# Cross-attention queries: all eight tiles prepared ahead of the loop and read in place

## The edit

All eight tiles are prepared in the first block, in turn, with two buffers for the normalised tile, its rest and the stack of terms. The statistics are taken of all eight tiles at once, ahead of the first. GpSimd splits the keys of batch 0, as it does for the others, and from the third tile on makes the last query term. `q_stackT` is now ordered batch, head, row, and the scores take their weights from it at an address worked out from the unit. The slots, their transfers and the tasks in the loop are gone; the loop of each engine is one loop and not two.

```diff
-        qslot = [sb(f"qslot{i}", [STACK, 2, P], BF16) for i in range(SLOTS)]
+        qcols = q_stackT[:].rearrange("p b h s -> p (b h s)")
...
-                    last = nc.tensor.matmul(sc_flat[:, lo:hi], qslot[s][:, h, :], kslot[s][:, lo:hi],
+                    last = nc.tensor.matmul(sc_flat[:, lo:hi], qcols[:, bass.ds(i * 2 * P + h * P, P)], kslot[s][:, lo:hi],
                                             start=True, stop=True)
...
             @block.gpsimd
             def _(pool):
+                load_ctx(pool, 0)
...
+                for part in range(K_PARTS):
+                    split(pool, carrier, 0, part)
+                    if part in (0, 3, 5):
+                        store_part(pool, 0, part // 2)
                 load_ctx(pool, 1)
+                for t in range(LATE_THIRD, PAIRS):
+                    pool.wait_ge(q2_ready, t + 1)
+                    nc.gpsimd.tensor_tensor(q_stack[:, t % 2, :, 5, :], third_of(t), q_stack[:, t % 2, :, 3, :],
+                                            ALU.subtract).then_inc(q3_pool, 1)
...
             @block.vector
...
+                for t in range(PAIRS):
+                    if t % 2 == 0:
+                        dve.wait_ge(x_in[t // 2], 16)
+                    last = v.bn_stats(bn[:, t, :], X[:, t, :])
+                link(last)
...
+                for t in range(PAIRS):
+                    s = t % 2
+                    qn, rn = xq[:, s, :], xr[:, s, :]
...
+                    link(v.tensor_scalar(qn, X[:, t, :], mv[:, t, 0:1], rstd[:, t:t + 1], ALU.subtract, ALU.mult))
+                    if t >= 2:
+                        dve.wait_ge(tr_ready, 4 * (t - 1))
+                    v.tensor_copy(q_stack[:, s, :, 0, :], qs).then_inc(q1_ready, 1)
+                    dve.wait_ge(q1_ready, t + 1)
+                    if t >= LATE_THIRD + 2:
+                        dve.wait_ge(q3_pool, t - LATE_THIRD - 1)
+                    link(v.tensor_tensor(rs, qs, q_stack[:, s, :, 0, :], ALU.subtract))
+                    v.tensor_copy(q_stack[:, s, :, 3, :], rs).then_inc(q2_ready, 1)
+                    if t < LATE_THIRD:
+                        dve.wait_ge(q2_ready, t + 1)
+                        v.tensor_tensor(q_stack[:, s, :, 5, :], rs, q_stack[:, s, :, 3, :],
+                                        ALU.subtract).then_inc(q3_ready, 1)
+                    if t >= 1:
+                        evac(t - 1)
+                evac(PAIRS - 1)
...
             @block.scalar
...
+                for t in range(PAIRS):
+                    act.wait_ge(q1_ready, t + 1)
+                    for term in (1, 2):
+                        nc.scalar.copy(q_stack[:, t % 2, :, term, :], q_stack[:, t % 2, :, 0, :]).then_inc(copy_act, 1)
+                    act.wait_ge(q2_ready, t + 1)
+                    nc.scalar.copy(q_stack[:, t % 2, :, 4, :], q_stack[:, t % 2, :, 3, :]).then_inc(copy_act, 1)
+                    if t >= 1:
+                        evac(t - 1)
+                evac(PAIRS - 1)
...
         @block.tensor    # the loop
-                if task is not None:
-                    turn_queries(task, pair if known(k - 3) else None)
                 if k % 2 == 0 and known(k - 1):
                     turn(i - 1, k - 1, range(TAIL, CHUNKS))
-                if task is not None:
-                    pe.wait_ge(q_evac, task - QUARTERS + 1)
                 if k % 2 == 0 and known(k - 3):
                     back(pair)
```

More of the change, by code:

```diff
@@ L1074, in split @@
             if part == 0:
-                wait_count(pool, k_stored, 48 * (b - 1))
-                pool.wait_ge(k_in, 16 * b)
+                wait_count(pool, k_stored, 48 * b)
+                pool.wait_ge(k_in, 16 * b + 16)
                 carry_wait(pool, carrier)
@@ L1104, in phase_cross_attention, with load @@
         pv_done = sem("pv_done")
-        q_evac = sem("q_evac")
+        qcols = q_stackT[:].rearrange("p b h s -> p (b h s)")
         kp = kparts.rearrange("b q (g d) t -> b g q d t", d=HD)
[L1108 to L1124, removed]
+        def load(sp, b, g, j, first, parts_in=None):
             i = b * KV_HEADS + g
-            if b > 0:
-                sp.wait_ge(k_stored, 48 * b)
+            if parts_in is not None:
+                sp.wait_ge(*parts_in)
             if not first:
                 sp.wait_ge(max_ready, 2 * (i - SLOTS) + 2)
+            row = 0
             for nq in (3, 2, 1):
-                load_part(sp, b, g, j, nq)
-            load_queries(sp, b, g, j)
+                sp.dma_start(kslot[j][row:row + nq * HD, 0:CTX_LEN],
+                             kp[bass.ds(b, 1), bass.ds(g, 1), 0:nq].rearrange("o u q d t -> (o u q) d t"),
+                             ).then_inc(slot_loaded[j], 16)
+                row += nq * HD
         def load_v(sp, i, s, first):
@@ L1144, in sb1 @@
                 return c1.enter_context(nc.sbuf_tensor(name, shape, dt))
[L1146 to L1160, removed]
@@ L1161, in phase_cross_attention @@
-            copy_act, tr_ready = sem1("copy_act"), sem1("tr_ready")
-            ev_act, ev_dve = sem1("ev_act"), sem1("ev_dve")
+            xq = sb1("xq", [P, 2, DM])
+            xr = sb1("xr", [P, 2, DM])
+            q_stack = sb1("q_stack", [P, 2, HEADS, NTERM, HD], BF16)
+            qtp = [c1.enter_context(nc.psum_tensor(f"qtp{i}", [STACK, 8, P], BF16)) for i in range(4)]
+            x_in = [c1.enter_context(nc.semaphore(f"x_in{i}")) for i in range(PAIRS // 2)]
+            id_zero = c1.enter_context(nc.semaphore("id_zero"))
@@ new lines, in phase_cross_attention @@
+            id_ready = c1.enter_context(nc.semaphore("id_ready"))
+            chain = c1.enter_context(nc.semaphore("ln_chain"))
+            var_ready = c1.enter_context(nc.semaphore("var_ready"))
+            std_ready = c1.enter_context(nc.semaphore("std_ready"))
+            q1_ready = c1.enter_context(nc.semaphore("q1_ready"))
+            q2_ready = c1.enter_context(nc.semaphore("q2_ready"))
+            q3_ready = c1.enter_context(nc.semaphore("q3_ready"))
+            q3_pool = c1.enter_context(nc.semaphore("q3_pool"))
@@ L1163, in phase_cross_attention, with third_of @@
+            copy_act = c1.enter_context(nc.semaphore("copy_act"))
+            LATE_THIRD = 2
+            def third_of(t):
+                return xr[:, t % 2, :].rearrange("p (h d) -> p h d", d=HD)
+            tr_ready = c1.enter_context(nc.semaphore("tr_ready"))
+            ev_act = c1.enter_context(nc.semaphore("ev_act"))
+            ev_dve = c1.enter_context(nc.semaphore("ev_dve"))
             block = c1.enter_context(nc.Block())
@@ L1167, in _ @@
             def _(sp):
[L1168 to L1188, removed]
+                for i in range(PAIRS // 2):
+                    sp.dma_start(X[:, 2 * i:2 * i + 2], x_tiles[2 * i:2 * i + 2].rearrange("t p d -> p t d")
+                                 ).then_inc(x_in[i], 16)
                 for half in range(2):
                     sp.dma_start(maskrow[half * SEQ:(half + 1) * SEQ, :], mask).then_inc(mask_in, 16)
-                for q in range(3):
-                    store_first(q)
                 for j in range(2):
                     load_v(sp, j, j, True)
-                for nq in (1, 2, 3):
-                    load_rows(0, nq)
+                sp.wait_ge(k_stored, 48)
                 sp.wait_ge(ev_act, 2)
                 sp.wait_ge(ev_dve, 2)
-                load_queries(sp, 0, 0, 0)
+                for j in range(SLOTS):
+                    load(sp, 0, j, j, True)
             @block.gpsimd
             def _(pool):
+                load_ctx(pool, 0)
                 nc.gpsimd.memset(ident[:], 0.0).then_inc(id_zero, 1)
@@ L1220, in link @@
                     dve.wait_ge(chain, n[0])
[L1222 to L1235, removed]
@@ L1246, in _ @@
[L1246 to L1254, removed]
@@ L1255, in _ @@
[L1255 to L1260, removed]
-                    evac(q)
-                stats(2)
-                for t in range(1, PAIRS):
+                for t in range(PAIRS):
+                    if t % 2 == 0:
+                        dve.wait_ge(x_in[t // 2], 16)
+                    last = v.bn_stats(bn[:, t, :], X[:, t, :])
@@ L1264, in _ @@
+                link(last)
+                for t in range(PAIRS):
                     last = v.bn_aggr(mv[:, t, :], bn[:, t, :])
                 link(last)
-                v.tensor_scalar(var[:, 1:], mv[:, 1:, 1], EPS, None, ALU.add).then_inc(var_ready, 1)
+                v.tensor_scalar(var[:], mv[:, :, 1], EPS, None, ALU.add).then_inc(var_ready, 1)
+                dve.wait_ge(std_ready, 1)
+                link(v.reciprocal(rstd[:], std[:]))
+                link(v.tensor_tensor(newt[:], rstd[:], rstd[:], ALU.mult))
@@ new lines, in _, with evac @@
+                link(v.tensor_tensor(newt[:], newt[:], var[:], ALU.mult))
+                link(v.tensor_scalar(newt[:], newt[:], -0.5, 1.5, ALU.mult, ALU.add))
+                link(v.tensor_tensor(rstd[:], rstd[:], newt[:], ALU.mult))
```

(188 more changed lines are left out.)

56 lines of the change are left out of this document (12 added, 44 removed).

## The program it belongs to

```python
# x: (16, 64, 512)   ctx: (16, 1601, 128)   mask: (64, 1601)
def xattn(q, k, v, mask):                      # 32 heads, 8 key/value heads, head size 16
    xq = q.reshape(b, s, 8, 4, 16)
    xk, xv = k.reshape(b, t, 8, 16), v.reshape(b, t, 8, 16)
    scores = einsum('bsgrd,btgd->bgrst', xq, xk) / sqrt(16) + mask
    probs = softmax(scores, axis=-1)
    return einsum('bgrst,btgd->bsgrd', probs, xv).reshape(b, s, 512)
x = x + xattn(layernorm(x), ctx, ctx, mask)
x = x + latent_attention(layernorm(x), ...)    # not touched
x = x + ffn(layernorm(x), ...)                 # not touched
```

## Where the time went without the edit

| | |
|---|---|
| median of 3 runs | 1899.94 us (1897.59 to 1902.59) |
| the profiled execution | 1900.15 us, its span 1898.6 us |
| busy, whole span | TensorE 96%, VectorE 67%, ScalarE 46%, GpSimd 36% |
| granted TensorE clock, whole span | 0.987 of full speed |
| granted clock, 0 to 60 us | 0.77 |
| loop of the cross-attention | 28.2 us to about 880 us |
| TensorE busy, 100 to 400 us | 95.66 + 93.98 + 94.55 us of 300 |
| TensorE busy, 500 to 800 us | 97.74 + 97.75 + 97.69 us of 300 |

### One profiled run, no edit

How to read it: one execution, slowest core, us unless ns; L and a number is a source line. 1 busy time by engine, 2 the same in 40 slices (tenths; PEclk the granted TensorE clock), 3 DMA queues, 4 the chain that set the end, 5 groups by cost and what they waited for, 6 DMA issues and landing times. The chain is left out here.

```text
span 1898.6 us, 46891 instructions
## 1 busy us (share of the span) xinstructions
PE 1813.5 (96%) x16732; PEld 1161.4 (61%) x16732; DVE 1279.8 (67%) x2140; ACT 877.6 (46%) x1881; POOL 682.0 (36%) x742
## 2 busy tenths in 40 slices
PE   3999999999999999998999999999999999999998
PEld 2667676667676677676456556556556556544545
DVE  5666666666666666665367777777777775599875
ACT  2677777776666666665333333333333333221111
POOL 2677877777777777754000000000000000000000
PEclk7999999999999999999999999999999999999999
DMA  5334434333444434332311111111111101000000
GB/s 168 102 114 116 117 93 112 110 112 116 123 123 119 120 108 119 115 90 60 149 35 41 33 33 39 37 33 40 34 33 39 37 28 35 1 0 6 11 11 17
DMA packets 110729, 134.26 MB, mean 71 GB/s; under 512 B 47184, under 2 KB 79824, under 8 KB 110672
## 3 DMA queue, kind: packets, MB, share of 16 engines
q1 hardware_dynamic: 104912, 102.82, 19.2%
q0 software_dynamic: 5760, 30.74, 4.7%
HBM read 99.16 MB, written 28.06 MB: 67 GB/s over the span
## 5 line engine op out<-in xcount | busy, mean ns | idle before, releaser
L1591 DVE CUSTOM_DVE_ANT_0 shift<-scores,maskrow 128x1601 f32<-128x1601 f32 x256 | 467.7, 1827 | 319.8 <-PE scores L1474 319.7
L1682 ACT ACTIVATE probsT<-tring 128x512 f32<-128x512 f32 (+1 forms) x896 | 441.2, 570 | 124.5 <-PE tring L1495 114.9
L1365 POOL TENSOR_SCALAR shift<-shift,negmax 128x1601 f32<-128x1601 f32 x256 | 411.4, 1610 | 222.3 <-DVE negmax L1591 219.0
L525 PE MATMUL rope_ps<-xT,wslot 128*128 128x512 f32 x1024 | 466.2, 598 | 1.8 <-DVE out_ps L624 1.8
L1495 PE MATMUL tring<-ident,shift 128*128 128x128 f32 x3072 | 400.5, 279 | 18.4 <-ACT probsT L1682 10.7
L1495 PEld LDWEIGHTS tring<-ident,shift 128*128 128x128 f32 x3072 | 335.1, 142 | 64.2 <-ACT probsT L1682 35.1
L525 PEld LDWEIGHTS rope_ps<-xT,wslot 128*128 128x128 f32 x1024 | 184.4, 190 | 200.6 <-issue 197.9
L506 POOL COPY vpair<-vnat 64x32 f32 (+1 forms) x256 | 53.5, 209 | 671.9 <-PE out_ps L561 624.2
L1474 PE MATMUL scores<-kslot,qslot 96*128 96x512 bf16 (+1 forms) x1024 | 219.5, 337 | 22.2 <-DMA qslot<-q_stackT 11.9
L725 ACT ACTIVATE aprobs<-aprobs 128x512 f32<-128x512 f32 x128 | 80.6, 630 | 229.1 <-DVE aprobs L655 229.1
L645 DVE COPY qb<-rope_ps 64x512 f32<-64x512 f32 x128 | 88.9, 694 | 144.8 <-PE rope_ps L525 142.2
(11 more groups left out here) (177 smaller groups left out, 1969.6 us busy)
## 6 DMA issues: line engine op xcount, KB each, us to landing
kslot<-kparts_scratch SPq DMA_DIRECT2D x128, 150.1 KB
kparts_scratch<-kpart POOLq DMA_DIRECT2D x45, 400.2 KB, 4.7
wslot<-in_wq_rope SPq DMA_DIRECT2D x64, 256.0 KB, 2.6
vslot<-in_ctx_v SPq DMA_DIRECT2D x128, 110.5 KB, 2.1
kslot<-kparts_scratch SPq DMA_DIRECT2D x128, 100.1 KB
kfull<-in_ctx_kT POOLq DMA_DIRECT2D x15, 800.5 KB, 8.3
kslot<-kparts_scratch SPq DMA_DIRECT2D x128, 50.0 KB
qslot<-q_stackT SPq DMA_DIRECT2D x128, 48.0 KB
```

What stands on the lines that cost most here:

```text
L525: last = nc.tensor.matmul(rope_ps[half][:], wslot[s][:, ch, :], xT[:, ch, half * 512:(half + 1) * 512], start=(ch == 0), stop=(ch == DC - 1))
L1365: g.tensor_scalar(shift[j][:, 0:CTX_LEN], shift[j][:, 0:CTX_LEN], -1.0, negmax[:, j:j + 1], ALU.mult, ALU.add).then_inc(moved, 1)
L1591: v.tensor_tensor_reduce(out=shift[j][:, 0:CTX_LEN], in0=sc_flat[:, 0:CTX_LEN], in1=maskrow[:], scale=-1.0, scalar=3.0e38, op0=ALU.add, op ...
L1682: a.activation(dst, src, ACT.Exp).then_inc(exped, 1)
```

## A guess before measuring

The prediction took TensorE to bound the attention loop. It summed 33 us of later start, less 24.5 for tasks, 2.5 for statistics and 3 for a warmer TensorE, to +3 us: 1903 us, range 1889 to 1926.

## On the chip

About level: a run takes 0.19% more time than it did.

Over 20 runs each, the kernel after took 1902.47 us (1898.63 to 1905.01) and the kernel before 1899.05 us (1895.59 to 1903.61). The ratio is 1.0019, with an interval of 1.0012 to 1.0026: slower by 3.4 us, with an interval of 2.3 to 4.9 us. The profiled execution of the kernel after took 1900.67 us; its span of 1899.1 us is only 0.5 us above the one of before, so the two profiles are not a typical pair, and the difference is followed stage by stage.

The account below looks back on a forecast made before the run.

Parts of the forecast that it names:

- The tasks in the loop: Attention loop: each of 28 query tasks costs 0.88 us on the path; removing them saves 24.5 us.
- The preparation ahead of the loop: Ahead of the attention loop: preparing all eight tiles puts the first score matmul at about 61 us, 33 us later.
- 4.3 us a tile: Ahead of the loop: ScalarE's 3.8 us of copies and evictions a tile, with handshakes 4.3 us, eight times 34.
- The hold of small VectorE operations by GpSimd: Ahead of the loop: small VectorE operations are held while GpSimd splits the first keys, 4 us.
- The start of the loop: First units of the attention loop: 2.5 us saved on statistics and some 3 us on a warmer TensorE.
- 2.5 us for the statistics: Between the loop's first two units: the statistics there go away, saving 2.5 us.
- a warmer TensorE: At the start of the attention loop: a warmer TensorE saves some 3 us.
- The rival of the computed address: Score weights in the loop: if TensorE's sequencer can't hide the address, 0.1 us in each of 256 halves, 25 us more.
- the slots' transfers are off the path: Attention loop: query-slot transfers are off the path once the loop runs, so removing them adds nothing to the gain.

## Review

### Why the total was right and two of its steps were not

The prediction was 1903 us, 3 us above before; measured was 1902.47 us, 3.4 us above. The sum came out by steps that failed in opposite ways.

**The main cause of the slowdown lies in a stage that nobody changed.** The cross-attention came out nearly even: its loop started 24.6 us later than in before and ended 1.7 us earlier. The latent attention behind it, whose source is the same, went from 691.5 to 695.0 us. Its loop lost 0.145 us where TensorE jumps back to the loop's start, in each of 25 turns. With two spare transposes ahead of that stage, which run once, are overwritten, and move the loop's instructions, the turn was as short as before; that kernel took 1898.84 us beside 1902.73 us of the kernel after and had a ratio of 1.000 (0.9989 to 1.001) to the kernel before. No step of the prediction spoke of this. That the rest came out even, and not as a gain, is due to a second cost, of 4.6 us, that the sum did not hold either: the computed address of the score weights, taken up below.

**The tasks in the loop: right.** Their removal was put at 24.5 us, 0.88 us for each of 28. Between unit 6 and unit 64 the kernel after was 23.3 us faster. With the computed address taken out (query slots put back, tiles still prepared ahead) the same stretch was 25.25 us faster than before, 371.01 against 396.26 us.

**The preparation ahead of the loop: mis-sized.** The prediction put the first score 33 us later; it was 24.6 us later, at 52.8 us and not 61. The wrong term is 4.3 us a tile. It was 3.4 us: ScalarE and VectorE overlap nearly in full, and the handshakes between them cost next to nothing, as ScalarE has 3.7 us of copies a tile (by the profile the end of one tile's overlaps the start of the next) and VectorE 3.4 us. Over eight tiles that is 7 us less than forecast. The hold of small VectorE operations by GpSimd, put at 4 us, was right in kind. One on 128x8 took 3.83 us and ended at 20.72 us, just after the GpSimd subtractions of the keys that ended at 20.69 us; two more took 1.43 and 1.14 us, where their neighbours of the same size took 0.17 us. Together that is 5.9 us, and the first tile still started at 20.96 us and not at 18 + 4 = 22 us, as the rest of the statistics took less time than foreseen. The Trainium skill, on the page SBUF — State Buffer, section Who interferes with whom, says that a VectorE instruction with two inputs in SBUF contends with a GpSimd instruction that reads SBUF, and that such contention is an exclusive lock. The trace agrees for the 3.83 us operation, which has two such inputs and ends 0.03 us after the subtractions, though by the profile it started 0.43 us ahead of the first of them.

**The start of the loop: right in kind, and smaller.** 2.5 us for the statistics and 3 us for a warmer TensorE were foreseen, 5.5 us together. By unit 6 it was 4.15 us in one pair of profiles, and 3.25 us with a second profile of the kernel after. From the first score to unit 6 the granted clock was 0.80 of full speed over 47.3 us in before, where TensorE had idled for 11.9 us just ahead, and 0.84 over 42.7 us in after, where it had transposed queries until 1.8 us ahead. Both are means between its two levels, 1.2 and 2.4 GHz. An estimate from these rows: 47.3 x 0.20 - 42.7 x 0.16 = 2.6 us less at reduced clock, near the 3 us. How the gain splits between the two was not measured apart.

**The rival of the computed address: real, and five times smaller.** It was put at 0.1 us in each of 256 halves, 25 us, and left out of the sum; no row of the kernel before gave the 0.1 us. TensorE's sequencer does one register operation of 0.05 us a half, and it shows only where the matmul waits for VectorE's maximum, in one half of every two units: there 0.14 us pass from the maximum to the weight load, and 0.05 us in the kernels without the computed address. That is 0.036 us a unit, or an estimated 0.036 x 128 = 4.6 us for all: the kernel with one fixed address and the one with slots both needed 383.6 us for 60 units, where the kernel after needed 385.7 us.

**That the slots' transfers are off the path: right.** With the query slots and their transfers put back, 60 units took 383.56 us, the same as with one fixed address and no transfer (383.58 us). The whole kernel took 1896.06 us, 0.998 of the kernel before timed beside it (0.9966 to 0.9994). Of what it gained on the kernel after, 2.8 us lie in the cross-attention loop and 3.5 us in the latent loop, which lay well in it too. The part of the change that took the slots away thus made the kernel slower.

In sum, the prediction added 33 - 24.5 - 2.5 - 3 = +3. Measured stage by stage in one pair of profiles it was 24.1 - 4.15 - 23.3 + 1.6 (the loop behind the tasks, where the address costs and nothing is given back) + 3.6 (the latent loop's place) = +1.85 us, and 3.4 us over 20 runs, 2.3 to 4.9 by the interval. By this reading, which counts to VectorE's first maximum and not to the first score, the preparation was overestimated by 8.9 us. Against it stand 5.2 us of costs that the sum did not have, the address behind the tasks and the placement, and gains that came out 2.6 us smaller than foreseen (among the tasks the address takes 1.9 us of them). That the total came within 1 us of the forecast is the luck of errors that cancelled. Where the remaining 1.5 us between the pair and the 20 runs come from stays open; the two stretches left out of this sum alone vary by 2.4 and 2.7 us between executions.

### What to carry to other kernels

Work moved out of a loop that an engine fills and into a lead-in that nothing overlaps is paid in full there: compare the sum of the pieces on the busiest engine of the lead-in (3.4 to 3.7 us a tile here) with what the loop gives back (4 x 0.88 = 3.5 us for the four tasks of a tile). A transfer that nobody waits for is not a cost, while a register operation between a semaphore and a matmul can be one. And before a difference of 0.2% is put down to a change, look at the stages that it does not touch: a gap that comes back once in every turn of a loop can be a matter of where the code lies, and one or two spare instructions ahead of it can tell.

### What the runs showed of the hardware

The gap of TensorE's weight loads behind the latent loop's jump back is 0.25 us in five programs (the kernel before, with the query slots put back, with one fixed address, with one and with two spare transposes). In the kernel after it is 0.38 us in 24 of 25 turns, in both of its profiles, with the same instructions in the loop. The branch takes 0.21 us in all of them; the added 0.14 us stand between the loop's first semaphore instruction and the weight load. The Trainium skill, on the page Runtime: NRT & Kernel Launch, section Instruction fetch mechanics, says that a taken branch whose target is outside the window that is held forces a DMA fetch of the target's page before execution goes on. No such fetch is seen here: between 1150 and 1400 us the queues of the kernel after moved one packet of instructions in some eleven turns, and in the same window the kernel before and the one with two spare transposes moved one each:

```profile
q1 hardware_dynamic: 5632, 8.98, 12.5%
q14 instruction: 1, 0.01, 0.0%
```

So the slow turn is not such a fetch, and what in the sequencer depends on the loop's place was not found. It was shown only that a shift of TensorE's instructions takes the gap away, and that one program of six has it.
